# First group of a gated cross-attention kernel: statistics by batch, Wq and Wk in halves, q in pass order, identity products at the start

## Chip, cores and metric

The kernel runs on one core of one Trainium2 chip. The metric is the device time of one execution in microseconds. Three timed runs of the kernel before gave 415.89 (median), 415.56 and 417.08.

## What is computed

Sixteen batches of 112 tokens of width 512 attend to 375 context tokens each and to themselves, through one head of width 512. A feed-forward layer with quantised weights follows. Both results are added to x through tanh gates. Cut to its core:

```python
q = einsum('bsd,ed->bse', layernorm(x), wq)
k = concatenate([ctx, einsum('bsd,ed->bse', layernorm(x), wk)], axis=1)
v = concatenate([ctx, einsum('bsd,ed->bse', layernorm(x), wv)], axis=1)
attn = softmax(einsum('bqd,bkd->bqk', q, k) / sqrt(512))
x = x + tanh(g_xattn) * einsum('bqd,ed->bqe', attn @ v, wo)
h = silu(bitlinear(layernorm(x), w1)) * bitlinear(layernorm(x), w3)
out = x + tanh(g_ffn) * bitlinear(h, w2)
```

## The kernel before

The program is written out by hand for each engine: every engine has its own list of instructions, and semaphores join them. The first half (up to about 250 us) runs over eight groups of two batches each. Tensors in 32-bit floats are split into a high and a low half, and a product is made as three passes, high times high, high times low, low times high (`PASSES`), all summed in one PSUM bank by `products` (line 912). The second half projects the attention's output and runs the feed-forward layer over 14 tiles of 128 tokens.

One group in the first half goes like this. SP loads x, the context as keys (`load_k`, line 209) and as values (`load_v`, line 214), all through one queue in program order, with a wait ahead of each load until its only buffer is free again. VectorE makes the layernorm statistics (`stats`) and, after ScalarE's square root (`std_of`), normalises (`normalise`, lines 617 to 623). TensorE transposes x into PSUM (`transpose_x`), ScalarE copies the high half out (`x_hi`), VectorE subtracts for the low half (`x_lo`). TensorE makes q and k in four parts of 24 products (`qk`, j = 0, 1 for q, 2, 3 for k), then `v` and `scores` for each of the two batches, the transposes of the probabilities, and `values`. High halves of results come from ScalarE, low halves from VectorE.

POOL splits the context: `split` (line 326) makes the high and the low half of the keys, waits until all parts of the projection weights are split (`pw_lo`), and does the same with the values. Batch 0 comes before batch 1; the loads of batch 1 wait for batch 0's splits. TensorE's `scores(g, u)` wait for `k_split[u]`, its `values(g, u)` for `v_split[u]`.

The first group has extra work at its head. Wq comes as two loads (the first and the second half of its output columns, in rows of 256 elements, 1 KB), then the two gate scalars, Wk whole, the first keys, Wv whole, the first values, the next group's x, the second keys (lines 247 to 259). `PW` (line 169) lists the four weight parts. ScalarE makes their high halves (lines 498 to 505), with x's high halves after the first part and q's first part before Wv; VectorE makes the low halves (lines 720 to 728), with x's low halves after the first. TensorE waits for the constants, transposes both batches of x, makes a small product on the gates, and starts `qk(0, (0,))`, which waits for both low halves of x and the first low half of Wq before its first product.

On VectorE, `magnitudes` sums the absolute values of one chunk of feed-forward weights; four chunks are loaded in each of the first three groups, through the same SP queue and two buffers.

## Time and profile before

| | |
|---|---|
| timed runs, median (lowest to highest) | 415.89 us (415.56 to 417.08) |
| the profiled execution's own time | 416.03 us |
| its span | 414.2 us |
| TensorE matmul busy | 393.7 us, 95% of the span |
| VectorE, ScalarE, POOL busy | 240.0, 215.8, 195.4 us |
| DMA | 64.96 MB, 157 GB/s in the mean |

The profile is one execution. Its times are from the span's start. A busy engine in this table says little about a single stage: TensorE's matmuls are pipelined, so the start-to-start distance of two products is the price of one, not the duration printed beside it. A timeline row gives the start, the duration, the line of the kernel and the tiles; brackets name what the engine waited for. `bank` is a PSUM bank, and L915 is the line in `products` that all products come from, so the tiles tell them apart. For the first group the order in time matters more than sums: who was last, for whom.

### The profile page before, as it was taken

To read this page: it belongs to the slowest core of one execution; us is meant where nothing else is said; L and a number is where in the kernel's file an instruction comes from. 1 tells how busy PE (TensorE), PEld (TensorE's weight loads), DVE (VectorE), ACT (ScalarE), POOL (GpSimd) and SP (SyncE) were. 2 spreads that over 40 slices of the span, in tenths; PEclk is the share of its full clock that TensorE was granted. 3 is DMA by queue.
4 is the path that set the end of the run, shared out by engine and by line. 5 is a ranking of instruction groups with operands and counts; after the bars stand their busy time and mean duration, and the time that the engine had idled before them with its cause. 6 is when DMAs were issued, how large, how long until landed. Compare 5 with 4: busy or idle time off the path is not lost.

```text
span 414.2 us, 7221 instructions
## 1 busy us (share of the span) xinstructions
PE 393.7 (95%) x2400; PEld 299.0 (72%) x2400; DVE 240.0 (58%) x494; ACT 215.8 (52%) x313; POOL 195.4 (47%) x134
## 2 busy tenths in 40 slices
PE   2997999999999999999999999999989999999995
PEld 1985978988978978979889878888535555555542
DVE  4568568366235243351441445677687788788774
ACT  4433243253253677778665333221576767777661
POOL 1678684865965846748559400011043323423410
PEclk9999999999999999999999999999999999999999
DMA  7768898693625847867944165452000100100102
GB/s 247 296 223 287 265 323 270 201 349 119 186 86 190 299 162 217 323 206 190 340 153 156 67 168 183 131 174 100 2 2 27 51 25 25 51 25 25 50 0 78
DMA packets 19606, 64.96 MB, mean 157 GB/s; under 512 B 2052, under 2 KB 3076, under 8 KB 19204
## 3 DMA queue, kind: packets, MB, share of 16 engines
q1 hardware_dynamic: 19588, 64.73, 46.3%
q8 instruction: 11, 0.18, 0.2%
q14 instruction: 7, 0.06, 0.0%
HBM read 57.38 MB, written 7.34 MB: 156 GB/s over the span
## 4 chain that ended last, share of the span: by engine, by line
PE 87%; DVE 5%; ACT 2%; issue 2%; DMA 1%; POOL 1%; SPq 0%; POOLq 0%; DVEq 0%; ACTq 0%
PE bank L915 80%; PE bank L955 2%; PE bank L1069 2%; PE bank L972 2%; DMA wraw<-wqT 1%; PE bank L922 1%; DVE hid L789 1%; ACT hid L547 1%; DVE xb L622 1%; DVE hamax L798 1%; PE bank L1080 1%; PE bank L1028 1%; ACT hid L532 1%; POOL hq L362 1%; DVE yb L832 0%
## 5 line engine op out<-in xcount | busy, mean ns | idle before, releaser
L915 PE MATMUL bank<-ffn_ternary,xqT 128*128 128x512 bf16 (+1 forms) x336 | 70.8, 361 | 1.0 <-DVE hid L789 1.0
L362 POOL TENSOR_SCALAR hq<-hid 128x768 bf16<-128x768 f32 (+1 forms) x27 | 20.8, 779 | 85.8 <-ACT hid L547 85.8
L339 POOL TENSOR_TENSOR v_lo<-vraw,v_hi 125x1536 fp32r<-125x1536 f32 x16 | 56.1, 3508 | 1.3
L915 PEld LDWEIGHTS bank<-ffn_ternary,xqT 128*128 128x128 bf16 x336 | 32.2, 98 | 33.8 <-issue 2.4
L332 POOL TENSOR_TENSOR kT_lo<-kraw,kT_hi 128x1500 fp32r<-128x1500 f32 x16 | 50.3, 3141 | 1.3
L337 POOL TENSOR_SCALAR v_hi<-vraw 125x1536 fp32r<-125x1536 f32 x16 | 23.7, 1483 | 38.4 <-PE bank L915 29.2
L330 POOL TENSOR_SCALAR kT_hi<-kraw 128x1500 fp32r<-128x1500 f32 x16 | 25.2, 1577 | 33.9 <-PE bank L915 18.4
L789 DVE SCALAR_TENSOR_TENSOR hid<-bank,xdq,hid 128x512 f32<-128x512 f32 (+1 forms) x42 | 29.4, 703 | 16.4 <-ACT hid L532 15.7
L915 PE MATMUL bank<-xT_hi,wq_hi 128*128 128x224 f32 x128 | 36.8, 288 | 1.7 <-DVE xT_lo L628 1.7
L634 DVE TENSOR_TENSOR qT_lo<-bank,qT_hi 128x448 fp32r<-128x448 f32 x16 | 10.0, 625 | 45.5 <-ACT qT_hi L395 45.4
L915 PE MATMUL bank<-xT_lo,wq_hi 128*128 128x224 f32 x128 | 36.1, 282 | 0.0
L915 PE MATMUL bank<-xT_hi,wq_lo 128*128 128x224 f32 x128 | 36.1, 282 | 0.0
L532 ACT ACTIVATE hid<-bank,xdq 128x512 f32<-128x512 f32 (+1 forms) x42 | 27.0, 645 | 17.4 <-PE bank L915 17.4
L915 PE MATMUL bank<-xT_hi,wk_lo 128*128 128x224 f32 x128 | 35.2, 275 | 0.0
L915 PE MATMUL bank<-xT_hi,wk_hi 128*128 128x224 f32 x128 | 35.1, 275 | 0.0
L915 PE MATMUL bank<-xT_lo,wk_hi 128*128 128x224 f32 x128 | 34.9, 273 | 0.0
L547 ACT ACTIVATE hid<-hid,magic,hmul 128x768 f32<-128x768 f32 (+1 forms) x27 | 24.9, 968 | 13.4 <-DVE hmul L806 13.3
L351 POOL TENSOR_SCALAR xc<-xc,xmul 128x512 f32<-128x512 f32 x14 | 9.7, 692 | 46.3 <-DVE xmul L780 46.3
L915 PE MATMUL bank<-ffn_ternary,hqT 128*128 128x512 bf16 x121 | 27.9, 379 | 0.6 <-ACT hqT L542 0.6
L915 PEld LDWEIGHTS bank<-xT_hi,wq_hi 128*128 128x128 f32 x128 | 25.6, 200 | 2.1 <-DVE xT_lo L628 1.8
L915 PE MATMUL bank<-kT_hi,qT_hi 128*112 128x488 f32 x64 | 25.3, 395 | 1.0 <-issue 1.0
L915 PE MATMUL bank<-v_hi,pT_hi 125*112 125x512 f32 x64 | 25.9, 405 | 0.3 <-DVE wmean L708 0.3
(131 smaller groups left out, 1006.5 us busy)
## 6 DMA issues: line engine op xcount, KB each, us to landing
ffn_raw<-wffn SPq DMA_DIRECT2D x24, 704.0 KB, 6.0
vraw<-ctx SPq DMA_DIRECT2D x16, 768.0 KB, 5.2
kraw<-ctxT SPq DMA_DIRECT2D x16, 750.0 KB, 5.8
xb<-x SPq DMA_DIRECT2D x16, 224.0 KB, 5.7
o_dram<-ob SPq DMA_DIRECT2D x16, 224.0 KB, 5.3
ot<-o_dram SPq DMA_DIRECT2D x14, 256.0 KB, 2.7
x<-x SPq DMA_DIRECT2D x7, 512.0 KB, 3.7
out<-yb SPq DMA_DIRECT2D x14, 256.0 KB, 2.0
```

What stands on the lines that cost most here:

```text
L330: eng.tensor_scalar(kT[HI][:, u, :, 0:KC], kraw[:, :, :], 1.0, 0.0, ALU.mult, ALU.add).then_inc(k_hi[u], 1)
L332: eng.tensor_tensor(kT[LO][:, u, :, 0:KC], kraw[:, :, :], fr(kT[HI][:, u, :, 0:KC]), ALU.subtract).then_inc(k_split[u], 1)
L337: eng.tensor_scalar(vv[HI][0:CK, u, 0:3, :], vraw[0:CK, :, :], 1.0, 0.0, ALU.mult, ALU.add).then_inc(vc_hi[u], 1)
L339: eng.tensor_tensor(vv[LO][0:CK, u, 0:3, :], vraw[0:CK, :, :], fr(vv[HI][0:CK, u, 0:3, :]), ALU.subtract).then_inc(v_split[u], 1)
L351: eng.tensor_scalar(xc[:, u, :], xc[:, u, :], col["xmul"][:, u:u + 1], MAGIC, ALU.mult, ALU.add).then_inc(xr_ok[u], 1)
L362: eng.tensor_scalar(hq[:, u, a], hid[:, u, a], -MAGIC, 1.0, ALU.add, ALU.mult).then_inc(hq_ok[u], 1)
L532: nc.scalar.activation(hid[:, u, c:c + n], a[:, 0:n], ACT.Silu, scale=xdq[:, u, 0:1]).then_inc(silu_ok[u], 1)
L547: nc.scalar.activation(hid[:, u, a], hid[:, u, a], ACT.Identity, bias=magic[:, 0:1], scale=col["hmul"][:, u:u + 1]).then_inc(hr_ok[u], 1)
L634: V.tensor_tensor(qT[LO][:, d, :], two(Q_BANK[j % 2]), fr(qT[HI][:, d, :]), ALU.subtract).then_inc(qk_lo[j % 2], 1)
L789: V.scalar_tensor_tensor(out=hid[:, u, a:a + n], in0=b[:, 0:n], scalar=xdq[:, u, 1:2], in1=hid[:, u, a:a + n], op0=ALU.mult, op1=ALU.mult) ...
L915: ins = nc.tensor.matmul(dst, a, b, start=(n == 0), stop=(n == len(pairs) - 1))
L955: ins = nc.tensor.transpose(PT_BANK[0:CK, c * TQ:(c + 1) * TQ], prob[:, u, c * CK:(c + 1) * CK], ident[0:TQ, 0:TQ])
```

## The change

Only the head of the first group is changed; the later groups run the same instructions as before (a few semaphore counts shift by one).

- Layout: on the host Wq and Wk are laid out so that each half of the output columns is one contiguous block, and each of the two is loaded as two halves of 4 KB per partition. `wraw` is flat, and `raw(n)` views part n. `PW` has five parts now.
- Order of the loads: x, Wq's two halves, Wk's two halves, the gates, Wv, then the first keys and values. The first keys stood ahead of Wv.
- POOL makes the high halves of Wq's two parts, ahead of its first `split`. ScalarE keeps Wk's two and Wv's.
- Statistics of the first two batches go batch by batch (`first_x`, `first_std`): statistics, square root, reciprocal and normalisation have one column each.
- VectorE: x's low halves come ahead of all weight parts. Then the low halves of Wq's two parts and Wk's first, q's first part, Wk's second, q's second part, Wv's.
- TensorE: `first_q(j)` makes both q parts of the first group with the passes as the outer loop: first all four high-high products, then high-low, then low-high, each with a wait for just its operands. The other parts wait for one weight part each.
- TensorE: `keep_clock` issues 32 products of the bf16 identity with itself before the first transposes and 8 after them, into the bank that `values` uses later.
- The product on the gates comes after `first_q(0)`. Two semaphores that nobody waits for are merged.

```diff
-        PW = [(0, slice(0, D // 2)), (0, slice(D // 2, D)), (1, slice(0, D)), (2, slice(0, D))]
+        EARLY, LATE = slice(0, D // 2), slice(D // 2, D)
+        PW = [(0, EARLY), (0, LATE), (1, EARLY), (1, LATE), (2, slice(0, D))]
...
+        def raw(n):
+            i, e = PW[n]
+            a = 0 if e.start == 0 else DC * D // 2
+            w = e.stop - e.start
+            return wraw[:, i, a:a + DC * w].rearrange("p (c e) -> p c e", e=w)
...
-            for n, e in enumerate((slice(0, D // 2), slice(D // 2, D))):
-                eng.dma_start(wraw[:, 0, :, e], wqT[:, :, e]).then_inc(pw_in[n], 16)
+            for n in range(4):
+                eng.dma_start(raw(n), (wqT, wkT)[n // 2][n % 2, :, :, :]).then_inc(pw_in[n], 16)
...
-            eng.dma_start(wraw[:, 1, :, :], wkT).then_inc(pw_in[2], 16)
+            eng.dma_start(raw(4), wvT).then_inc(pw_in[4], 16)
             load_k(0, 0)
-            eng.dma_start(wraw[:, 2, :, :], wvT).then_inc(pw_in[3], 16)
             load_v(0, 0)
...
+            for n in range(2):
+                eng.wait_ge(pw_in[n], 16)
+                eng.sem_inc(go, 1)
+                eng.tensor_scalar(wsp[0][HI][:, :, PW[n][1]], raw(n), 1.0, 0.0, ALU.mult, ALU.add).then_inc(wq_hi, 1)
             for u in range(2):
                 split(0, u)
...
+            def first_std(u):
+                act.wait_ge(mv_ok, u + 1)
+                nc.scalar.activation(std[:, u:u + 1], mv[:, u, 1:2], ACT.Sqrt, bias=epsc[0:TQ, 0:1]).then_inc(std_ok, 1)
...
-            std_of(0)
-            for n, (i, e) in enumerate(PW):
-                if n == 3:
+            for u in range(2):
+                first_std(u)
+            for u in range(2):
+                x_hi(0, u)
+            for n in range(2, len(PW)):
+                if n == 4:
                     qk(0, 0)
                 act.wait_ge(pw_in[n], 16)
-                nc.scalar.copy(wsp[i][HI][:, :, e], wraw[:, i, :, e]).then_inc(pw_hi, 1)
-                if n == 0:
-                    x_hi(0, 0)
-                    x_hi(0, 1)
+                nc.scalar.copy(wsp[PW[n][0]][HI][:, :, PW[n][1]], raw(n)).then_inc(pw_hi, 1)
...
+            def first_x():
+                for u in range(2):
+                    dve.wait_ge(x_in[u], 16)
+                    V.bn_stats(bn[:, u, :], xb[:, u, :]).then_inc(bn_ok[u], 1)
+                    dve.wait_ge(bn_ok[u], 1)
+                    V.bn_aggr(mv[:, u, :], bn[:, u, :]).then_inc(mv_ok, 1)
+                for u in range(2):
+                    dve.wait_ge(std_ok, u + 1)
+                    V.reciprocal(rstd[:, u:u + 1], std[:, u:u + 1]).then_inc(rstd_ok, 1)
+                    dve.wait_ge(rstd_ok, u + 1)
+                    V.tensor_scalar(xb[:, u, :], xb[:, u, :], mv[:, u, 0:1], rstd[:, u:u + 1],
+                                    ALU.subtract, ALU.mult).then_inc(xn_ok[u], 1)
+                for u in range(2):
+                    x_lo(0, u)
+
+            def w_lo(n):
+                if n < 2:
+                    dve.wait_ge(wq_hi, n + 1)
+                else:
+                    dve.wait_ge(pw_hi, n - 1)
+                w, e = wsp[PW[n][0]], PW[n][1]
+                V.tensor_tensor(w[LO][:, :, e], raw(n), fr(w[HI][:, :, e]), ALU.subtract).then_inc(pw_lo, 1)
...
-            stats(0)
-            normalise(0)
-            for n, (i, e) in enumerate(PW):
-                if n == 3:
-                    qk(0, 0)
-                    qk(0, 1)
-                dve.wait_ge(pw_hi, n + 1)
-                V.tensor_tensor(wsp[i][LO][:, :, e], wraw[:, i, :, e], fr(wsp[i][HI][:, :, e]), ALU.subtract).then_inc(pw_lo, 1)
-                if n == 0:
-                    x_lo(0, 0)
-                    x_lo(0, 1)
+            first_x()
+            for n in range(3):
+                w_lo(n)
+            qk(0, 0)
+            w_lo(3)
+            qk(0, 1)
+            w_lo(4)
             group(0, w=True, first=True)
...
+            def first_q(j):
+                w = wsp[0]
+                for e in range(2):
+                    o = 2 * j + e
+                    for n, (a, b) in enumerate(((HI, HI), (HI, LO), (LO, HI))):
+                        if n == 0:
+                            pe.wait_ge(wq_hi, j + 1)
+                            for s in xT_hi:
+                                pe.wait_ge(s, 1)
+                        elif n == 1:
+                            for s in xT_lo:
+                                pe.wait_ge(s, 1)
+                        else:
+                            pe.wait_ge(pw_lo, j + 1)
+                        for c in range(DC):
+                            ins = nc.tensor.matmul(Q_BANK[j][:, e * 2 * TQ:(e + 1) * 2 * TQ], w[a][:, c, o * P:(o + 1) * P],
+                                                   xT[b][:, c, :], start=(n == 0 and c == 0), stop=(n == 2 and c == DC - 1))
+                ins.then_inc(qk_mm[j], 1)
+
+            def keep_clock(n):
+                for _ in range(n):
+                    nc.tensor.matmul(AV_BANK[:, 0:P], identb[:, :], identb[:, :], start=True, stop=True)
...
             pe.wait_ge(consts, 11)
+            keep_clock(WARM[0])
             transpose_x(0, 0)
             transpose_x(0, 1)
+            keep_clock(WARM[1])
+            first_q(0)
             pe.wait_ge(g_in, 32)
             nc.tensor.matmul(AV_BANK[:, 0:2], ones[0:1, :], gin[0:1, :], start=True, stop=True).then_inc(sum_mm, 1)
-            qk(0, (0,))
             group(0, first=True)
```

## Rows read from the trace of the kernel before

**Rows 1.** The page, part 4: the chain that ended last, shares by engine

```profile
PE 87%; DVE 5%; ACT 2%; issue 2%; DMA 1%; POOL 1%; SPq 0%; POOLq 0%; DVEq 0%; ACTq 0%
```

**Rows 2.** Chain in order of time: start us, us, engine tile line

```profile
8.62 1.23 DVE wq_lo L725
9.85 1.07 DVE xT_lo L628 x2
...
11.01 21.54 PE bank L915 x132
32.58 0.59 ACT v_hi L404
33.19 0.69 DVE v_lo L642
...
33.99 3.66 DVE xb L622
37.70 1.06 PE bank L922 x8
...
58.42 1.02 issue
```

**Rows 3.** Timeline, TensorE: start us, us, line, output<-weights,moving

```profile
12.19 0.41 PE L915 MATMUL bank<-xT_hi,wq_lo 128*128 128x224 f32 x1
12.40 0.41 PE L915 MATMUL bank<-xT_hi,wq_hi 128*128 128x224 f32 x1
...
16.36 0.28 PE L915 MATMUL bank<-xT_hi,wq_lo 128*128 128x224 f32 x1
16.47 0.28 PE L915 MATMUL bank<-xT_hi,wq_hi 128*128 128x224 f32 x1
...
24.18 0.39 PE L915 MATMUL bank<-wv_hi,xT_hi 128*112 128x512 f32 x1
...
26.95 0.38 PE L915 MATMUL bank<-kT_hi,qT_hi 128*112 128x488 f32 x1
...
29.59 0.39 PE L915 MATMUL bank<-wv_hi,xT_hi 128*112 128x512 f32 x1
...
32.73 0.46 PE L915 MATMUL bank<-kT_hi,qT_hi 128*112 128x488 f32 x1
```

**Rows 4.** Timeline of POOL; in brackets idle time before and its releaser

```profile
1.95 0.29 POOL L323 TENSOR_SCALAR_AFFINE_SELECT identb<-identb 128x128 bf16<-128x128 bf16 x1
13.40 3.48 POOL L330 TENSOR_SCALAR kT_hi<-kraw 128x1500 fp32r<-128x1500 f32 x1 [11.16 <-DMA kraw<-ctxT]
...
27.68 1.44 POOL L330 TENSOR_SCALAR kT_hi<-kraw 128x1500 fp32r<-128x1500 f32 x1
29.20 3.14 POOL L332 TENSOR_TENSOR kT_lo<-kraw,kT_hi 128x1500 fp32r<-128x1500 f32 x1
32.33 1.49 POOL L337 TENSOR_SCALAR v_hi<-vraw 125x1536 fp32r<-125x1536 f32 x1
33.90 3.46 POOL L339 TENSOR_TENSOR v_lo<-vraw,v_hi 125x1536 fp32r<-125x1536 f32 x1
```

**Rows 5.** Timeline of VectorE

```profile
13.29 2.29 DVE L725 TENSOR_TENSOR wk_lo<-wraw,wk_hi 128x2048 fp32r<-128x2048 f32 x1 [1.25 <-ACT wk_hi L502]
...
20.12 2.28 DVE L725 TENSOR_TENSOR wv_lo<-wraw,wv_hi 128x2048 fp32r<-128x2048 f32 x1
...
55.15 1.62 DVE L661 TENSOR_REDUCE wabs<-ffn_raw 128x1408 f32 x1 [3.61 <-DMA ffn_raw<-wffn]
```

**Rows 6.** Windows: stretch us, busy by engine, PEclk, DMA share, GB/s

```profile
3.50:4.50 1.00, 0.00 (x0) 0.00 (x0) 0.64 (x2) 0.00 (x0) 0.00 (x0) 1.00 0.78 159
4.50:6.50 2.00, 0.00 (x0) 0.00 (x0) 1.54 (x6) 0.30 (x1) 0.00 (x0) 1.00 0.88 273
9.00:16.00 7.00, 5.28 (x25) 5.23 (x25) 5.33 (x5) 3.29 (x4) 2.60 (x1) 1.00 1.00 421
```

**Rows 7.** Tile xb up to 75 us: duration ns min/median/max

```profile
L622 DVE TENSOR_SCALAR xb<-xb,mv,rstd x6: 532/542/3651, 6.0 to 67.4; 112x512 f32<-112x512 f32 x6
```

More of the change, by code:

```diff
@@ L27 @@
 NW = float(F * D)
+WARM = (32, 8)
 HCH = [(0, 512), (512, 512), (1024, 384)]
@@ L104, in flamingo_kernel @@
         sb("skip_vraw", [P, 3, D], fp32, start)
-        wraw = sb("wraw", [P, 3, DC, D], fp32, start)
+        wraw = sb("wraw", [P, 3, DC * D], fp32, start)
         start.close()
@@ L135, in flamingo_kernel @@
         g_in, sum_mm, gates_ok = sem("g_in"), sem("sum_mm"), sem("gates_ok")
-        pw_in, pw_hi, pw_lo = sems("pw_in", 4), sem("pw_hi"), sem("pw_lo")
+        pw_in, wq_hi, pw_hi, pw_lo = sems("pw_in", 5), sem("wq_hi"), sem("pw_hi"), sem("pw_lo")
         x_in, bn_ok, mv_ok = sems("x_in"), sems("bn_ok"), sem("mv_ok")
@@ L150, in flamingo_kernel @@
         wo_in, wo_hi_ok, wo_lo_ok = sem("wo_in"), sem("wo_hi_ok"), sem("wo_lo_ok")
-        pool_go, dve_go = sem("pool_go"), sem("dve_go")
+        go = sem("go")
         ot_in, x1_in = sems("ot_in"), sem("x1_in")
@@ L328, in split @@
                 eng.wait_ge(s_mm[u], g)
-                eng.sem_inc(pool_go, 1)
+                eng.sem_inc(go, 1)
                 eng.tensor_scalar(kT[HI][:, u, :, 0:KC], kraw[:, :, :], 1.0, 0.0, ALU.mult, ALU.add).then_inc(k_hi[u], 1)
@@ L335, in split @@
                 eng.wait_ge(av_mm[u], g)
-                eng.sem_inc(pool_go, 1)
+                eng.sem_inc(go, 1)
                 eng.tensor_scalar(vv[HI][0:CK, u, 0:3, :], vraw[0:CK, :, :], 1.0, 0.0, ALU.mult, ALU.add).then_inc(vc_hi[u], 1)
@@ L349, in quant_x @@
                 eng.wait_ge(xmul_ok[u], i + 1)
-                eng.sem_inc(pool_go, 1)
+                eng.sem_inc(go, 1)
                 eng.tensor_scalar(xc[:, u, :], xc[:, u, :], col["xmul"][:, u:u + 1], MAGIC, ALU.mult, ALU.add).then_inc(xr_ok[u], 1)
@@ L353, in quant_x @@
                 eng.wait_ge(xq_mm[u], i)
-                eng.sem_inc(pool_go, 1)
+                eng.sem_inc(go, 1)
                 eng.tensor_scalar(xq[:, u, :], xc[:, u, :], -MAGIC, 1.0, ALU.add, ALU.mult).then_inc(xq_ok[u], 1)
@@ L360, in quant_h @@
                     eng.wait_ge(h_mm[u], i)
-                    eng.sem_inc(pool_go, 1)
+                    eng.sem_inc(go, 1)
                     eng.tensor_scalar(hq[:, u, a], hid[:, u, a], -MAGIC, 1.0, ALU.add, ALU.mult).then_inc(hq_ok[u], 1)
@@ L613, in stats @@
                     dve.wait_ge(bn_ok[u], g + 1)
-                    dve.sem_inc(dve_go, 1)
+                    dve.sem_inc(go, 1)
                     V.bn_aggr(mv[:, u, :], bn[:, u, :]).then_inc(mv_ok, 1)
             def normalise(g):
-                dve.wait_ge(std_ok, g + 1)
+                dve.wait_ge(std_ok, g + 2)
                 V.reciprocal(rstd[:, :], std[:, :]).then_inc(rstd_ok, 1)
-                dve.wait_ge(rstd_ok, g + 1)
+                dve.wait_ge(rstd_ok, g + 2)
                 for u in range(2):
@@ L928, in qk @@
                 for j in js:
-                    pe.wait_ge(pw_lo, min(j + 1, 3))
+                    pe.wait_ge(pw_lo, j + 1)
                     pe.wait_ge(qk_lo[j % 2], 2 * g + j // 2)
@@ L936, in qk @@
                     ins.then_inc(qk_mm[j % 2], 1)
+            def first_q(j):
[11 more added lines that the diff above has]
+                        else:
+                            pe.wait_ge(pw_lo, j + 1)
+                        for c in range(DC):
[5 more added lines that the diff above has]
+                    nc.tensor.matmul(AV_BANK[:, 0:P], identb[:, :], identb[:, :], start=True, stop=True)
             def v(g, u):
@@ L982, in group @@
             def group(g, first=False, scales=False, last=False):
-                qk(g, (1, 2, 3))
+                if first:
+                    first_q(1)
+                    qk(g, (2, 3))
+                else:
+                    qk(g, (1, 2, 3))
                 v(g, 0)
@@ L1147, in chunks, with halves @@
         return np.ascontiguousarray(w.T.reshape(w.shape[1] // P, P, w.shape[0]).transpose(1, 0, 2))
+    def halves(w):
+        return np.ascontiguousarray(chunks(w).reshape(P, DC, 2, D // 2).transpose(2, 0, 1, 3))
     c = np.asarray(ctx_2048)
@@ L1159 @@
         "g_ffn": np.ascontiguousarray(g_ffn),
-        "wqT": chunks(L0_xattn_wq), "wkT": chunks(L0_xattn_wk), "wvT": chunks(L0_xattn_wv), "woT": chunks(L0_xattn_wo),
+        "wqT": halves(L0_xattn_wq), "wkT": halves(L0_xattn_wk), "wvT": chunks(L0_xattn_wv), "woT": chunks(L0_xattn_wo),
         "wffn": np.ascontiguousarray(ffn),
```

1 line of the change is left out of this document (added).

## The prediction

> **What bounds the kernel now.** I read the chain of waits first: TensorE holds 87% of it [rows 1]. What is won in the first group therefore stays won if TensorE is the last to be late afterwards. So I read the same chain in order of time up to 60 us [rows 2]. The reader is to see four things. TensorE's products begin at 11.01 us, behind a Wq subtraction and two x subtractions on VectorE. From there it runs without a gap to the end of the second batch's scores, 32.73 + 2.7 = 35.4 [rows 3]. Then comes a hole up to 37.70, in which VectorE's `normalise` (3.66 us) is on the chain. And there is a second hole of 1.02 us at 58.42.
>
> TensorE's own order [rows 3] gives its prices. Its products of 224 columns start 0.21 us apart at 12 us and 0.11 apart at 16.4. Every product up to 15.8 us has the slow pace, while the granted clock is printed as 1.00 in all stretches [rows 6]. I take the two paces for the levels of 1.2 and 2.4 GHz; before the rise the engine had run gaplessly from 11.01. Between 11.0 and 15.8 there are some 23 products (4.8 us at 0.21), nearly all of `qk` part 0, and each could be 0.1 us shorter. A `qk` part is 24 products, 2.67 us at the fast pace; `v` takes 2.77 (24.18 to 26.95), `scores` 2.64 (26.95 to 29.59).
>
> Third I read POOL [rows 4]. It is the second bound: its k split of batch 1 ends at 29.20 + 3.14 = 32.34, and TensorE's `scores(0,1)` start at 32.73 with only four transposes (0.4) between, so this wait is already nearly the last one. After that `v_lo` starts at 33.90, `normalise` asks at 33.99, and it takes 3.65 us where its median is 0.54 [rows 7]. It ends 0.28 after `v_lo` (37.36): it was shut out. The other way round, POOL's `kT_hi` took 3.48 us in place of 1.44 beside VectorE's `wk_lo` at 13.29 [rows 4, 5].
>
> **The change, part by part.** The sum goes against the profiled execution: 416.03 us, a span of 414.2 and 1.8 around it; the median of the runs, 415.89, is 0.14 lower.
>
> Loads. Before, Wq comes in rows of 1 KB: the stretch from 4.5 to 6.5 us, where hardly anything else moves, has 273 GB/s, the one from 9 to 16, with long rows, 421 [rows 6]. Its 1.05 MB thus cost 3.8 us, where 2.5 would do. From 3.5 to 4.5 the rate is only 159, which may be the same cost or the ramp of a start. So the layout wins 1.3 us, at most 2.0 (0.6 more for the slow stretch), for all that is queued behind on SP. But k's first load is moved behind Wv, 1.05 MB, 2.5 us. It was there at 13.4; now 13.4 [rows 4] + 2.5 - (1.3 to 2.0), that is 13.9 to 14.6. I take 14.0, as an uninterrupted stream of long rows is what the later stretch shows. The gates' two loads move behind Wk's halves; TensorE now asks for them only after `first_q(0)`, so they cost nothing. SP issues one load more, in time where it waits for nothing.
>
> The Trainium skill, page "DMA: Bandwidth & Descriptors", section Specifications, speaks against this gain: it calls 512 B the smallest transfer for line rate, so rows of 1 KB would already have it. The trace differs (273 against 421 GB/s); by the rule the layout would win nothing, and k would land at 15.9.
>
> Statistics batch by batch: VectorE gains a reciprocal of one column and waits for its own results, ScalarE a second square root of one column. Batch 0 of x is ready some 0.1 earlier, batch 1 some 0.1 later. ScalarE loses the two Wq copies, the first of which ran ahead of its x copies. POOL takes them: 1024 elements at the rate of `kT_hi` (1500 in 1.44) make 0.98 each. If one of them meets `normalise`, batch 1 comes 0.5 to 1.2 later; I take 0.5. Batch 1 is then normalised at 7.6, and the x halves stand at about 9.3 (transposes 0.5, ScalarE's copy 0.5, VectorE's subtraction 0.6), not at 10.9.
>
> `first_q` in pass order starts with the high halves at about 8.7 and needs Wq's low half only as its third pass. VectorE: x subtractions to 9.3, `w_lo(0)` 1.2 [rows 2], 10.5. From there 4 + 12 products remain, 1.8 us at the fast pace: `first_q(0)` ends at 12.3 in place of 16.2, a gain of 3.9; `first_q(1)` at 15.0.
>
> Identity products: 32 at 128 columns. By the slow pace (0.21 for 224) that is 0.12 each, 3.9 us from 2.3 us on, when POOL has made the identity [rows 4], so until 6.2; x is not there before 6.4, its first batch is normalised from 6.0 on now [rows 7]. Eight more, 0.5 to 1.0, lie in the wait for ScalarE's x copies. Their own cost is nothing; without that cover it would be these 0.5 to 1.0. Whether they raise the clock no row shows; between nothing and 0.1 us on each of 23 products lies the bound, 0 to 2.3 us. I take the rise before `first_q`, since the engine is then busy for almost as long as it was before the rise at 15.8.
>
> **What comes next is POOL.** With the above, TensorE ends `qk` at 20.4, `v(0,0)` 23.2, `scores(0,0)` 25.9, `v(0,1)` 28.6, and asks for `scores(0,1)` at 29.0. But POOL and VectorE exclude each other in the splits. In turn: `w_lo(3)` until 14.8, `kT_hi` 1.44, `w_lo(4)` 2.28 [rows 5], `kT_lo` 3.14, `v_hi` and `v_lo` 5.1 (this needs all of `pw_lo`), `kT_hi` and `kT_lo` of batch 1 4.7: 31.5. That is 0.9 before 32.34, and `scores(0,1)` start at 31.5, 1.2 before 32.73. So of 3.9 won at the front 2.7 are given back in a new wait.
>
> The rows show POOL waiting for VectorE's subtraction and `normalise` for POOL; none shows VectorE's subtraction of two SBUF tensors arriving while POOL works. The Trainium skill, page "SBUF — State Buffer", section "SBUF: two separate sides", says that a shared port pair is held for the whole instruction in this case too. If they overlapped freely, k's second split would end at 28.2, `normalise` would meet `v_lo` at 30.2, and the gain at that place would be 4.0, close to the sum that follows.
>
> The hole before the transposes. `normalise(1)` follows `v(0,1)`'s low half on VectorE: 28.6 + 0.6 (ScalarE's high half) + 0.7 [rows 2] + 0.3 (the reciprocal and the steps between engines) = 30.2. It now asks while `kT_lo` holds (28.4 to 31.5), ahead of POOL's next instruction, so it gets in at 31.5, with its second half at the latest between `v_hi` and `v_lo`, done by 33.9. `scores(0,1)` end at 34.2, and no hole is left: `values(0,0)` at 35.0 in place of 38.76 [rows 2]. That is 3.7 in all, of which 2.5 is the hole.
>
> The second hole: VectorE's `magnitudes` waited 3.61 us for an ffn load at 55.15 [rows 5], and the last k half, which the scores need, is queued behind it. Its load is issued when `magnitudes(0,2)` is done, which moves by 3.7; the k load ahead of it by only 0.9. It lands 4 to 5 us earlier: 0 to 1.0 more, I take 0.4. From there on POOL waits for TensorE. Sum 1.2 + 2.5 + 0.4 = 4.1: **411.9 us**, by its own bounds (k's landing 13.9 to 14.6, second hole) 411.0 to 413.0.
>
> **Rivals.** (A) The order is lost. `w_lo(4)` and `kT_lo` ask within 0.1 us of each other (16.3). If POOL comes first, `w_lo(4)` ends at 21.6, `v(0,0)` waits for it, and `normalise` asks at 31.5, just when POOL turns to `v_hi`; its second half then stands behind `v_lo` until 37.1. `values(0,0)` at 37.6: 1.1 won, 414.9. For it: the margin is smaller than my landing times are sure. Against: `first_q(1)` would have to be late.
>
> (B) The identity products don't raise the clock. Then `first_q(0)` ends at 14.6 (24 at 0.21 from 9.4), `w_lo(3)` meets `kT_lo`, `pw_lo` is complete at 22.6 as before (22.4), k's second split ends at 32.35 and `normalise` comes late: 0.3 won, 415.7. For it: the gaps between 6 and 9 us.
>
> (C) Slower: k's load behind Wv makes POOL the whole bound. From its landing POOL needs 1.44 + 2.28 + 3.14 + 5.1 + 4.7 = 16.7; landing after 15.7 puts the second split later than now, and `normalise` behind POOL's whole row, as now. At a landing of 16.5 that is 0.8 lost, 416.8; 17.8 would be needed for 2.1. By the Trainium skill's rule on short rows (the page on DMA above) it would be 15.9, 416.2. For it: 1.05 MB ahead of it is certain, the gain from layout is not.
>
> **How the numbers follow.** A measurement of this kernel can tell about 0.5%, 2.1 us, from no change. Chances: forecast 0.47, (A) 0.23, (B) 0.18, (C) 0.12. The range from 410.9 to 416.4 takes in the forecast's bounds, (A), (B) and the mild part of (C), and leaves some 0.15. Below 413.9 lie the forecast and a little of (A) where both halves of `normalise` slip in: 0.50. Above 418 only the far end of (C), 0.05. Within: 0.45.
>
> **What would show it.** Right: products 0.11 us apart from the first of `first_q(0)`; `kraw` landing near 14; TensorE idle some 2.5 us before `scores(0,1)`; `normalise(1)` done by 34 with no hole before its transposes. Wrong: a slow pace after 10 us (B); a `normalise` of 3 us or more (A); POOL idle until 16 (C); or no idle time at `scores(0,1)`, which would say that POOL and VectorE don't exclude each other as I hold, and the time could then be under 411.

## The result and the profile after

The kernel after takes 414.54 us (median of 20 runs, 412.74 to 416.38), the kernel before in the same set of runs 415.89 (20 runs, 414.39 to 418.24): ratio 0.996, interval 0.9942 to 0.9977. That is 1.35 us less where 4.1 was forecast. The interval leaves out 1, so the kernel after is faster, but by less than the 0.5% that the prediction took as the least to be told. The profiled execution took 413.85 us, with a span of 412.0.

TensorE's timeline after, to be read beside [rows 3]:

```profile
2.30 3.59 PE L993 MATMUL bank<-identb 128*128 128x128 bf16 x32 [2.30 <-POOL identb L330]
6.12 1.26 PE L956 MATMUL bank<-ident,xb 112*128 112x112 f32 x8 [0.23 <-DVE xb L650]
...
8.23 0.71 PE L987 MATMUL bank<-xT_hi,wq_hi 128*128 128x224 f32 x4 [0.41 <-POOL wq_hi L351]
8.78 0.65 PE L987 MATMUL bank<-xT_lo,wq_hi 128*128 128x224 f32 x4
10.52 0.70 PE L987 MATMUL bank<-xT_hi,wq_lo 128*128 128x224 f32 x4 [1.09 <-DVE wq_lo L661]
...
12.49 0.38 PE L1078 MATMUL bank<-gin,ones 1*128 1x2 f32 x2
...
32.21 0.44 PE L949 MATMUL bank<-kT_hi,qT_hi 128*112 128x488 f32 x1 [1.26 <-POOL kT_lo L339]
...
34.94 0.55 PE L956 MATMUL bank<-ident,xb 112*128 112x112 f32 x4
37.32 0.60 PE L956 MATMUL bank<-ident,xb 112*128 112x112 f32 x4 [1.83 <-DVE xb L637]
37.90 0.46 PE L949 MATMUL bank<-v_hi,pT_hi 125*112 125x512 f32 x1
```

The front is as forecast: four products take 0.45 us (11.50 to 11.95), 0.11 each, from the start, and `first_q(0)` ends at 12.4. Then most of it is lost: `scores(0,1)` start 0.52 earlier than before, and `values(0,0)` at 37.90 0.83 earlier. (Below, an engine "asks" when it is ready to start an instruction, whether or not another holds it up.) POOL and VectorE show where (their timelines, to [rows 4, 5]):

```profile
15.22 1.45 POOL L337 TENSOR_SCALAR kT_hi<-kraw 128x1500 fp32r<-128x1500 f32 x1 [5.83 <-DMA kraw<-ctxT]
16.75 3.13 POOL L339 TENSOR_TENSOR kT_lo<-kraw,kT_hi 128x1500 fp32r<-128x1500 f32 x1
...
28.84 3.12 POOL L339 TENSOR_TENSOR kT_lo<-kraw,kT_hi 128x1500 fp32r<-128x1500 f32 x1
31.92 1.48 POOL L344 TENSOR_SCALAR v_hi<-vraw 125x1536 fp32r<-125x1536 f32 x1
33.48 3.50 POOL L346 TENSOR_TENSOR v_lo<-vraw,v_hi 125x1536 fp32r<-125x1536 f32 x1
```

```profile
8.52 3.08 DVE L661 TENSOR_TENSOR wq_lo<-wraw,wq_hi 128x1024 fp32r<-128x1024 f32 x2
...
16.89 5.14 DVE L661 TENSOR_TENSOR wv_lo<-wraw,wv_hi 128x2048 fp32r<-128x2048 f32 x1
...
31.98 5.29 DVE L637 TENSOR_SCALAR xb<-xb,mv,rstd 112x512 f32<-112x512 f32 x2
```

`wv_lo` asked 0.14 after POOL's `kT_lo` had begun and ended at 22.03, 2.15 after it; alone it takes 2.28 [rows 5]. `normalise(1)` asked 0.06 after `v_hi`. Both stood behind POOL: rival (A), by its own two steps. The windows, in the columns of [rows 6]:

```profile
4.50:6.50 2.00, 1.77 (x18) 1.51 (x15) 1.89 (x7) 0.59 (x2) 0.00 (x0) 1.00 0.97 348
9.00:16.00 7.00, 5.91 (x50) 5.59 (x50) 5.49 (x5) 4.76 (x5) 1.17 (x2) 1.00 1.02 413
```

The rate between 4.5 and 6.5 rose from 273 to 348, yet the keys landed at 15.22, not at 14.0. And 273 is one execution's number: the kernel before, in rows of 1 KB as well, has 334, 327 and 329 in e9, e13 and e14 below, and the kernel after 281 in e1.

This table is the thread of all that follows. It gives, from each profiled execution, when POOL took up the first keys and when TensorE began at five places (batches as in `scores(g, u)`); then the execution's time, the median of the kernel, and the median of the kernel before in the same set of runs. From `scores(2,0)` on, before and after need the same time (416.03 - 88.25 = 327.8, 413.85 - 86.19 = 327.7), and so do most others (327.6 to 327.8), so what counts for the first group is that column. Seven need more: e6 and e12 0.5, e2, e4 and e16 1.6, e18 3.8, e17 10. In e2, e4, e16 and e18 the granted clock fell to 0.50 between 302 and 312 us, far behind the change (shown at e4), so compare their profiled times with care. One of e1's 12 runs (419.57) was in a slower state and is left out of its ratio and of the means below.

| | keys | scores (0,1) | values (0,0) | scores (1,0) | scores (1,1) | scores (2,0) | profiled | median | before |
|---|---|---|---|---|---|---|---|---|---|
| before | 13.40 | 32.73 | 38.73 | 59.43 | 65.28 | 88.25 | 416.03 | 415.89 | |
| after | 15.22 | 32.21 | 37.90 | 57.42 | 63.21 | 86.19 | 413.85 | 414.54 | 415.89 |
| e1 | 15.69 | 32.17 | 35.60 | 55.26 | 62.47 | 85.98 | 413.68 | 414.58 | 416.15 |
| e2 | 16.44 | 32.90 | 37.76 | 57.45 | 63.91 | 87.05 | 416.36 | 414.87 | 416.15 |
| e3 | 15.85 | 32.45 | 37.42 | 56.95 | 63.33 | 86.47 | 414.04 | 413.96 | 416.15 |
| e4 | 15.53 | 34.38 | 40.20 | 59.73 | 65.52 | 88.68 | 417.94 | 416.03 | 416.15 |
| e5 | 12.86 | 30.70 | 36.46 | 55.98 | 61.77 | 84.74 | 412.43 | 414.46 | 415.93 |
| e6 | 15.71 | 32.20 | 35.62 | 56.81 | 62.66 | 85.64 | 413.87 | 414.79 | 415.93 |
| e7 | 15.77 | 32.23 | 35.66 | 55.20 | 60.99 | 85.66 | 413.39 | 414.23 | 415.93 |
| e8 | 16.61 | 33.06 | 38.07 | 57.60 | 63.57 | 86.73 | 414.30 | 414.32 | 415.93 |
| e9 | 13.30 | 32.68 | 38.70 | 58.22 | 64.01 | 87.19 | 414.83 | 416.28 | 415.93 |
| e10 | 13.12 | 30.95 | 34.36 | 53.91 | 60.78 | 83.95 | 411.57 | 413.86 | 415.93 |
| e11 | 13.06 | 30.91 | 34.32 | 53.86 | 59.65 | 84.30 | 412.11 | 414.10 | 415.93 |
| e12 | 16.16 | 32.62 | 36.04 | 55.56 | 61.35 | 86.69 | 414.97 | 415.33 | 415.93 |
| e13 | 13.18 | 32.28 | 35.70 | 56.84 | 64.68 | 87.81 | 415.64 | 416.19 | 416.19 |
| e14 | 13.57 | 33.02 | 40.11 | 61.21 | 66.99 | 89.96 | 417.61 | 416.19 | 416.19 |
| e15 | 15.79 | 32.27 | 37.27 | 56.80 | 62.59 | 85.56 | 413.18 | 414.43 | 416.19 |
| e16 | 13.47 | 31.32 | 34.75 | 54.28 | 60.06 | 83.98 | 413.23 | 411.48 | 416.19 |
| e17 | 12.90 | 30.74 | 34.15 | 56.80 | 64.18 | 95.63 | 433.54 | 432.08 | 416.76 |
| e18 | 12.81 | 30.64 | 34.06 | 53.66 | 59.45 | 82.42 | 413.91 | 413.90 | 416.76 |

### The profile page after: what moved, and what is told of

Its sections match the earlier page's. It is cut to its first block, busy times and chain, and to the rows that moved or that the text cites. A ratio compares the mean times of both kernels' runs of the same rounds, so it can differ in the third digit from the quotient of the medians.

```text
span 412.0 us, 7302 instructions
## 1 busy us (share of the span) xinstructions
PE 394.2 (96%) x2426; PEld 300.0 (73%) x2440; DVE 245.0 (59%) x496; ACT 215.0 (52%) x313; POOL 195.5 (47%) x136
## 4 chain that ended last, share of the span: by engine, by line
PE 86%; DVE 7%; issue 3%; ACT 2%; POOL 1%; DMA 1%; POOLq 0%; DVEq 0%; ACTq 0%
PE bank L949 77%; PE bank L1012 2%; PE bank L1132 2%; PE bank L1029 2%; PE bank L956 1%; DVE wv_lo L661 1%; PE bank L987 1%; DVE hid L823 1%; ACT hid L562 1%; DVE xb L637 1%; DVE hamax L832 1%; PE bank L1143 1%; PE bank L1091 1%; DMA xb<-x 1%; ACT hid L547 1%
## 5 line engine op out<-in xcount | busy, mean ns | idle before, releaser
L823 DVE SCALAR_TENSOR_TENSOR hid<-bank,xdq,hid 128x512 f32<-128x512 f32 (+1 forms) x42 | 29.4, 703 | 16.4 <-ACT hid L547 15.7
L337 POOL TENSOR_SCALAR kT_hi<-kraw 128x1500 fp32r<-128x1500 f32 x16 | 23.2, 1448 | 27.1 <-PE bank L949 19.9
L949 PE MATMUL bank<-xT_hi,wq_hi 128*128 128x224 f32 x112 | 31.2, 278 | 0.0
L949 PE MATMUL bank<-xT_hi,wq_lo 128*128 128x224 f32 x112 | 30.7, 274 | 0.0
L949 PE MATMUL bank<-xT_lo,wq_hi 128*128 128x224 f32 x112 | 30.7, 274 | 0.0
L949 PE MATMUL bank<-ffn_ternary,hqT 128*128 128x512 bf16 x110 | 25.5, 379 | 1.3 <-ACT hqT L557 0.8
L949 PE MATMUL bank<-wv_hi,xT_hi 128*112 128x512 f32 x64 | 25.3, 395 | 1.0 <-DVE wv_lo L661 1.0
```

Source lines behind the costliest of these rows:

```text
L337: eng.tensor_scalar(kT[HI][:, u, :, 0:KC], kraw[:, :, :], 1.0, 0.0, ALU.mult, ALU.add).then_inc(k_hi[u], 1)
L823: V.scalar_tensor_tensor(out=hid[:, u, a:a + n], in0=b[:, 0:n], scalar=xdq[:, u, 1:2], in1=hid[:, u, a:a + n], op0=ALU.mult, op1=ALU.mult) ...
L949: ins = nc.tensor.matmul(dst, a, b, start=(n == 0), stop=(n == len(pairs) - 1))
```

## The experiments

The first theory was that the front's gain is real and is lost in the order of POOL and VectorE; the rivals were that the gain is the clock alone, and that the later keys or POOL's chain take it. After the first runs came a third: the second group gives it back. "The good order" is the one in which `normalise(1)` gets through ahead of POOL's `v_lo`.

**e1: the kernel after, unchanged.**

> The changed kernel itself, for a second profile and as the base of the three others. Theory O (order): POOL and VectorE exclude each other; in the profiled execution w_lo(4) asked 0.14 us after kT_lo and normalise(1) 0.06 us after v_hi, so both lost. If such small margins decide, another execution may fall the other way: then normalise(1) is done by 34, the hole of 1.8 us before the transposes is absent, and the time is 411 to 412.5; with the same order it is 413.9 to 415. Rival L (loads): the order repeats, and the spread of the times has another cause.

Median 414.58, ratio 0.9947 (0.9924 to 0.9971). In this execution the order fell the other way, as forecast (VectorE's timeline):

```profile
16.60 2.68 DVE L661 TENSOR_TENSOR wv_lo<-wraw,wv_hi 128x2048 fp32r<-128x2048 f32 x1
...
30.39 3.43 DVE L637 TENSOR_SCALAR xb<-xb,mv,rstd 112x512 f32<-112x512 f32 x2
```

`wv_lo` is first, `normalise(1)` gets its second half in before `v_lo`, `values(0,0)` come at 35.60, 3.1 earlier than before, and `scores(1,0)` 4.2, as much as the whole forecast. But `scores(2,0)` are only 0.21 earlier than in the profile after, and the time is 413.68, where 411 to 412.5 was expected. Between `scores(1,0)` and `scores(1,1)` this execution needs 7.21 us, that of after 5.79. The same engine, later:

```profile
58.19 1.62 DVE L699 TENSOR_REDUCE wabs<-ffn_raw 128x1408 f32 x1 [3.04 <-DMA ffn_raw<-wffn]
59.73 0.68 DVE L680 TENSOR_TENSOR v_lo<-bank,v_hi 112x512 fp32r<-112x512 f32 x1
60.33 0.66 DVE L685 TENSOR_REDUCE rowmax<-bank 112x1 f32<-112x487 f32 x1
```

`magnitudes` waits for an ffn chunk, and the row maxima, which TensorE needs, are queued behind it. So the order varies between executions of one kernel, and the good one is worth little. In the profiles of e7 and e15, whose first group is the same, it fell well too.

**e2: POOL's v split of batch 1 waits for `normalise(1)`.**

```diff
                 eng.wait_ge(pw_lo, len(PW))
+                if isinstance(g, int) and u == 1:
+                    eng.wait_ge(xn_ok[1], 2)
```

> The changed kernel, but POOL's v split of batch 1 in the first group waits until normalise(1) is done. Theory O: normalise takes 1.0 us after kT_lo's end, no hole before the transposes of x (1.8 us and the 0.6 of the second four gone), values(0,0) some 2.4 us earlier; POOL's v_lo ends 1.1 later, which has 5 us of slack before values(0,1). 2.0 to 2.5 us faster than the changed kernel. Rival L: what follows is held by loads that wait for POOL (k and v of the next group), so the hole comes back in the second group: under 0.7 us.

414.87, ratio 0.9964 (0.9934 to 0.9994). `normalise(1)` took 2.26, and the hole is gone, but TensorE waited 3.40 us for `scores(0,1)`, and then (windows):

```profile
34.00:36.00 2.00, 2.00 (x7) 1.48 (x6) 0.00 (x0) 0.00 (x0) 1.92 (x2) 0.50 0.86 355
```

The granted clock is 0.50, the 1.2 GHz level; these scores took 4.16 us where after they took 2.73 (32.21 to 34.94). The median is no lower than that of e1, which leaves rival L (under 0.7 us).

**e3: Wv's low half ahead of q's second low half.**

```diff
             w_lo(3)
-            qk(0, 1)
             w_lo(4)
+            qk(0, 1)
```

> The changed kernel, but on VectorE w_lo(4) goes ahead of q's second low half. Theory O: w_lo(4) asks at about 15.1, beside kT_hi, and is done by 17.4 or 18.9, ahead of kT_lo; v(0,0) follows qk without the gap of 1.0 us, normalise(1) asks at 30.3 to 30.8 while kT_lo holds, gets in first and is done by 34: no hole. 2.0 to 2.5 us faster than the changed kernel, or 3.5 if w_lo(4) is ahead of kT_hi too. Rival P (POOL alone): POOL's splits end no earlier, normalise's second half is shut out by v_lo all the same, and the gain is under 0.7.

413.96, ratio 0.9954 (0.9924 to 0.9985). `wv_lo` ended at 18.02, but POOL's `kT_hi` now stood behind it for 3.48, and `scores(0,1)` came no earlier, as rival P said. After a wait of 2.2 the clock was 0.50 between 34 and 36 again.

**e4: no identity products.**

```diff
-WARM = (32, 8)
+WARM = (0, 0)
```

> The changed kernel without the 40 identity products. Theory O: products are 0.21 us apart until about 14 to 16 us, first_q(0) ends some 1.8 us later, first_q(1) 1.5 to 2.5 later; but kT_lo has the port by then as before, w_lo(4) ends at 22 all the same, and scores(0,1) wait for POOL at 32: within 0.5 us of the changed kernel. Rival C (clock): the clock is where the measured gain comes from, and without the products the time is 1.3 to 2 us longer.

416.03, ratio 1.000 (0.9972 to 1.0027): nothing is left of the gain, and the first theory's "within 0.5 us" fell; rival C held (1.5 us above e1). TensorE's timeline:

```profile
8.31 1.19 PE L987 MATMUL bank<-xT_hi,wq_hi 128*128 128x224 f32 x4 [0.72 <-POOL wq_hi L351]
...
18.56 1.05 PE L987 MATMUL bank<-xT_lo,wq_hi 128*128 128x224 f32 x4
19.41 1.05 PE L987 MATMUL bank<-xT_hi,wq_lo 128*128 128x224 f32 x4
```

Four products take 0.85 (0.21 each) until 20.7. What is needed earlier is made slower. The profiled execution, 417.94, also lost 1.6 us in the second half, to a fall of the clock (windows):

```profile
308.00:310.00 2.00, 2.00 (x6) 0.73 (x5) 1.58 (x8) 1.69 (x2) 0.45 (x1) 0.50 0.02 4
```

**e5: the first keys ahead of Wv again.**

```diff
-            eng.dma_start(raw(4), wvT).then_inc(pw_in[4], 16)
             load_k(0, 0)
+            eng.dma_start(raw(4), wvT).then_inc(pw_in[4], 16)
```

> The changed kernel with one part undone: the first keys are loaded ahead of Wv again. Theory W (waits): what TensorE wins at the front it now waits for POOL ahead of scores(0,1), for 1.3 to 4 us, and where this wait is long its clock falls to half for about 3.4 us; the late keys make that wait. With the keys at 12.7 instead of 15.2, kT_hi starts at 12.8, kT_lo is done by 18, POOL's v split starts when w_lo(4) is done (19 to 20), k's second split ends near 29.5 instead of 32, and scores(0,1) wait for less than 1 us. 1 to 2 us faster than the changed kernel; normalise(1) can still be shut out by v_lo. Rival D (data): Wv then lands 2 us later, w_lo(4) and with it v(0,0) too, and the total stays within 0.5 us.

414.46, ratio 0.9961 (0.9944 to 0.9979), as after, so rival D's number by the median. The profiled execution says more: `scores(0,1)` came 1.5 earlier than after, and although `normalise(1)` asked 0.44 after the second split's end and took 4.95 behind POOL, `values(0,0)`, `scores(1,0)` and `scores(2,0)` were all 1.4 to 1.5 earlier too, and the time 1.42 lower (412.43), as theory W had it. Earlier keys are kept through the second group. The median doesn't show it: ten of the 13 runs have a mean granted clock of 0.996 or less (414.69 in the mean), the three others, the profiled one among them, 0.999 or more (413.37).

**e6: e2's wait, and 40 identity products ahead of `scores(0,1)`.**

```diff
                 transpose_p(g, 0)
+                if first:
+                    keep_clock(40, Q_BANK[0])
                 scores(g, 1)
```

> The changed kernel, POOL's second v split waits for normalise(1) (as in e2_norm_first), and 40 identity products stand in TensorE's wait ahead of scores(0,1). Theory W: the clock no longer falls there, scores(0,1) take 2.7 us in every execution, values(0,0) start by 36, and executions with a mean granted clock under 0.995 become rare; 1.5 to 2.5 us faster than e2_norm_first and 1 to 2 than the changed kernel. Rival L (loads): TensorE's earlier arrival is taken back in the second group, where magnitudes wait for feed-forward weights; within 0.7 us of the changed kernel.

414.79, ratio 0.9975 (0.9952 to 0.9998). The clock held (mean granted clock 0.999 or more in 10 of 12 runs; 2 of 12 in e2), `values(0,0)` came at 35.62; by `scores(2,0)` only 0.55 of the 2.3 was left. Rival L (within 0.7 us of the changed kernel) held.

**e7: the sums of the second and third group as late as in the first.** `magnitudes(g, 0)` to `(g, 3)` stand after `v(g, 0)`, after x's low halves and at the group's end.

> The changed kernel, but in groups 1 and 2 magnitudes stand where they stand in group 0 (after the row maxima, after x's low halves, and two at the group's end), so that VectorE reaches the k halves, row maxima and normalise without waiting for feed-forward weights. Theory W: these waits bind only in executions with a good order in the first group (there scores(1,1) start 1.4 us late); 0.3 to 1.0 us faster than the changed kernel in the median, up to 1.5 in the best executions. Rival L: they are what takes most of the gain back; 1.5 to 2.5 us faster.

414.23, ratio 0.9967 (0.9946 to 0.9988). `scores(1,1)` come 5.79 after `scores(1,0)`: that wait is gone. But now `normalise(2)` meets POOL (3.27), and `scores(2,0)` are at 85.66. The median is 0.3 below after, too little to tell.

**e8: Wq and Wk in rows of 1 KB, all else as after.**

```diff
-eng.dma_start(raw(n), (wqT, wkT)[n // 2][n % 2, :, :, :])
+eng.dma_start(raw(n), (wqT, wkT)[n // 2][:, :, PW[n][1]])
```

> The changed kernel with one part undone: the weights' layout in memory is the old one, so the four loads of Wq and Wk have rows of 1 KB. Theory W: Wq and Wk take 1.3 us longer each 1 MB, the keys land at 17 to 18 instead of 15.2, POOL's second k split ends 1 to 2 us later: 0.5 to 2 us slower than the changed kernel. Rival D: POOL waits for w_lo(4) anyway, so nothing changes beyond 0.4 us.

The host lays the weights out as before, too. 414.32, ratio 0.9961 (0.9943 to 0.998): the layout is worth nothing that these runs can tell, as rival D said. The keys came at 16.61; in the nine kernels with the new layout and this order of loads between 15.22 and 16.44, in the middle 15.77.

**e9: the kernel before, with the identity products.** `keep_clock(32)` ahead of the transposes, `keep_clock(8)` after them.

> The kernel before with nothing but the 32 + 8 identity products added at the same places. Theory W (the clock is the whole gain, since POOL's splits set scores(0,1) in either layout): q's products still begin at about 11.0 but stand 0.11 apart from the first, its parts end 2.3 earlier, v(0,0) waits for Wv's low half at 22.4, POOL's second k split still ends at 32.3, scores(0,1) at 32.7, and normalise(1) now asks at about 32.3, where it may fall ahead of POOL's v_hi: values(0,0) 36.0 to 38.2, 413.9 to 415.3, as far below 415.9 as the whole change. Rival R (the statistics, the layout and the pass order are needed too, or the pace falls again in the wait from 6.4 to 11.0): 415.6 to 416.2.

416.28, ratio 1.0015 (0.9993 to 1.0037). Theory W falls, rival R holds within 0.1 us. Windows and timeline of TensorE:

```profile
8.00:12.00 4.00, 1.99 (x13) 1.82 (x11) 3.42 (x4) 2.62 (x5) 0.00 (x0) 0.70 1.01 418
12.00:16.00 4.00, 4.00 (x21) 4.00 (x21) 2.29 (x1) 1.20 (x2) 2.70 (x1) 0.50 1.00 420
```

```profile
10.52 0.53 PE L915 MATMUL bank<-xT_hi,wq_hi 128*128 128x224 f32 x1 [2.02 <-DVE xT_lo L628]
...
15.96 0.41 PE L915 MATMUL bank<-xT_lo,wq_hi 128*128 128x224 f32 x1
```

The clock was raised, and after a wait of 2.02 us it was at 0.50: products stood 0.21 apart until 16.4, as before. With e4 this is the clearest result: neither the rearranged front nor the identity products give a gain that can be told alone; together they give the 1.35. Which parts of the front are needed was not taken apart further than in e5 and e8.

**e10: e5 and e2 together. e11: e10 and e7.**

> The kernel after with keys loaded ahead of Wv, and POOL's v split of batch 1 made to wait for normalise(1). Theory O (order and POOL's chain are what the front's gain is lost to): keys at 12.9, second k split ends at 30.4, scores(0,1) 30.7 with under 1 us of wait, so the clock holds; normalise(1) 2.3 to 3.5 and done by 32.5, values(0,0) 34.2 (37.9 in the kernel after), second group's first scores 54.6 to 55.3, third group's 84.0 to 84.7: 411.8 to 412.6. Rival G (what is won ahead of the second group is taken back in it by the waits for ffn weights and by normalise(2) behind POOL): values(0,0) 34.2 as well, but the third group's first scores at 85.6, 413.5 to 414.5.

> As the last one, and the second and third group's absolute sums moved as late as in the first group. Theory G (VectorE stands in the second group's waits for ffn weights while row maxima and v's low halves queue behind it): second group's second scores at 59.7 to 60.3, normalise(2) no more than 1.5, third group's first scores 83.7 to 84.3, 411.4 to 412.2, and lower than without the move by 0.5 to 1. Rival P (the late place only hands the wait to POOL, as where it was tried alone: normalise(2) was 3.27 there and the third group came at 85.66): third group at 84.7 to 85.6, 412.6 to 413.8, no lower than without the move.

e10: 413.86, ratio 0.9949 (0.9924 to 0.9975); e11: 414.10, 0.9954 (0.993 to 0.9978). TensorE's wait for `scores(0,1)` is 0.79 in e10, and its profiled execution takes 411.57, the size of the forecast; `scores(1,0)` are 5.5 earlier than before, `scores(2,0)` 4.3, more than in any run so far. By the median, though, it is the 413.5 to 414.5 of rival G. e11 does what e7 did: `scores(1,1)` 1.13 earlier, `normalise(2)` 3.24, nothing won, as rival P said.

**e12: e6 with half of each ffn chunk loaded in the second and third group.**

> The kernel with POOL's wait for normalise(1) and the 40 identity products ahead of scores(0,1), and of each ffn chunk of the second and third group only the left 704 columns loaded (the sums run over the whole buffer, so half of what they add is the chunk before it: the scales are not the reference's). Theory G (the second group's loss is these loads' landing): VectorE's waits for ffn weights near 51 and 58 us fall from 2.5 and 3.0 to under 1, second group's first scores 54.8 to 55.4 where they stood at 56.81, third group's 83.9 to 84.5 where they stood at 85.64, 412.2 to 412.8. Rival P (POOL's splits hold the second group: k's last half stands between VectorE and POOL): third group's first scores stay at 85.4 to 85.8, 413.7 to 414.2.

415.33, ratio 0.9978 (0.9951 to 1.0006). Inconclusive, and neither theory's numbers: VectorE still waited 2.00, 0.97 and 2.69 us for chunks. `scores(1,0)` came 1.25 earlier than in e6, the keys 0.45 later, and halving the chunks did not take the waits away.

**e13: the kernel before with e2's wait.**

> The kernel before with one wait added: POOL's v split of the second batch waits for normalise(1). It prices the order alone, without the front. Theory O (the hole ahead of the second group's transposes is the order of normalise(1) and v_lo, and closing it is worth what it measures): normalise asks at 33.99, POOL is idle from 32.34, so it takes 1.1 and ends at 35.1; scores(0,1) end at 35.4, no hole, values(0,0) at 36.4 in place of 38.7; POOL's v split starts 2.8 later and its next k split with it (42.8 to 45.8), 413.6 to 414.6. Rival G (POOL's delay is paid for in the second group): second group's first scores 58.4 to 59.4 as before, 415.5 to 416.3.

416.19, ratio 1.0008 (0.998 to 1.0036). Nothing won, as rival G said: `values(0,0)` come 3.0 earlier, `scores(2,0)` only 0.44. VectorE's timeline has the giving back:

```profile
60.40 1.62 DVE L663 TENSOR_REDUCE wabs<-ffn_raw 128x1408 f32 x1 [3.67 <-DMA ffn_raw<-wffn]
```

**e14, e15, e16: before, after and e10 with 16 columns of each ffn chunk in the second and third group.**

```diff
-group(g, (4 * g, 2 * g))
+group(g, (4 * g, 2 * g, 16))   # columns loaded by load_w and summed by magnitudes
```

> The kernel before; of the ffn chunks of the second and third group only 16 columns are loaded and summed (the scales are not the reference's). It is the base of the next two. Theory G (ffn loads and their sums take time from the second group only where something arrives early there): the hole of 1.0 at 58.4 goes, little else, third group's first scores at 86.9 to 87.4, 414.4 to 415.0. Rival N (these sums cost each version alike): 413.0 to 414.0.

> The kernel after with the same cut in the second and third group. Theory G: executions in which normalise(1) comes ahead of v_lo now keep what they win (the third group's first scores 83.9 to 84.3, 411.6 to 412.2), those in which it comes behind stay at 86.0 to 86.2 (413.7); median 412.3 to 413.2, below the last kernel by about 2 or more, where the whole kernels differ by 1.35. Rival N: the same distance of 1.2 to 1.5 as between the whole kernels.

> Keys ahead of Wv and POOL's wait for normalise(1), with the same cut in the second and third group. Theory G: second group's first scores at 53.9 as without the cut, second ones at 59.4 (60.78 without it), third group's first scores at 82.7 (83.95 without it), so 410.2 to 410.8 where the clock holds; median 411.0 to 412.2, some 3 below the base of this cut, where without it the distance was 2.1. Rival N (POOL's splits hold the second group): third group's first scores 83.5 to 84.2, distance to the base 1.8 to 2.3.

Medians 416.19, 414.43 and 411.48; ratios 0.9985 (0.9962 to 1.0008), 0.9955 (0.993 to 0.9979) and 0.9893 (0.9858 to 0.9927). Without most of this work (and so with other scales than the reference's) before and after stay where they were; both theories for e14 had it faster. The version with forced order is 4.71 us below its base where with the work it was 2.07.

That can't be put down to what the second group takes back. The profile of e16 has `scores(2,0)` at 83.98, as in e10, and not at the 82.7 of theory G: `normalise(2)` took 2.50 behind POOL again (1.46 in e10). What differs is the clock: in e16 it held in six of eight runs (mean granted clock 0.999 or more, 411.28 in the mean), in e14 in one of 12 (414.12). At that level the distance is 2.8, with this one run as its base, and for e10 2.0 (412.55 against 414.57 for the kernel before in the same set), so by that some 0.8 of the 2.6 us goes with the ffn work directly; whether the work also makes the clock fall is not shown.

One such fall is in the profile of e14, whose first group is that of the kernel before: the clock is 0.57 from 40 to 44 us, and `scores(2,0)` come 1.7 later than before. e15 missed its number: 1.76 to the base, not 2 or more. Its order was the good one, but it waited 3.04 us for `scores(0,1)`, and the clock fell:

```profile
34.00:36.00 2.00, 2.00 (x7) 1.50 (x6) 0.52 (x2) 0.00 (x0) 2.00 (x1) 0.50 0.97 396
```

**e17: e10 with the wait for `normalise` in the first three groups. e18: e17 and e7.**

```diff
+            split(0, 0)
+            split(0, 1, True)
+            with eng.Fori(1, 3) as g:
+                split(g, 0)
+                split(g, 1, True)      # eng.wait_ge(xn_ok[1], g + 2)
```

> Keys ahead of Wv, and POOL's v split of the second batch waits for normalise in each of the first three groups, not in the first alone; the ffn work is whole. Theory G (the second group loses at VectorE's waits for ffn chunks, which delay the row maxima; the order of normalise(2) is not what holds it): as with the wait in the first group alone, second group's second scores at 60.8, third group's first scores 83.9 to 84.2, 411.5 to 411.9 where the clock holds. Rival P (normalise behind POOL's split in the second group is a loss of its own): third group's first scores under 83.6, 411.2 or less.

> As the last one, with the absolute sums of the second and third group moved as late as in the first. Alone the move brought the second group's second scores to 59.65 and lost it again to normalise(2) of 3.24 behind POOL. Theory G with the order forced in each group: second scores at 59.7, normalise(2) no more than 1.5, third group's first scores 82.7 to 83.3, 410.3 to 411.0 where the clock holds, median 0.6 or more below the last kernel. Rival P (POOL's delayed v split moves its next k split, and the loss with it): third group's first scores 83.9 to 84.5, no lower than the last kernel.

e17: 432.08, ratio 1.0355 (1.0329 to 1.0381); both theories missed. POOL's timeline, then in the same columns that of e18:

```profile
66.67 1.49 POOL L346 TENSOR_SCALAR v_hi<-vraw 125x1536 fp32r<-125x1536 f32 x1 [12.74 <-DVE xb L642]
```

```profile
61.93 1.49 POOL L346 TENSOR_SCALAR v_hi<-vraw 125x1536 fp32r<-125x1536 f32 x1 [7.96 <-DVE xb L642]
```

In e17 `normalise(2)` stands behind three `magnitudes`, so POOL was idle 12.74 us, with its next k split behind that. With the sums late (e18) POOL can afford its 7.96: 413.90 in six runs, ratio 0.9908 (0.9879 to 0.9937), an interval below that of the kernel after. That ratio leans on its base, which was 416.76 in this set; the median itself is only 0.64 below after. `scores(2,0)` are 5.8 earlier than before, the earliest of all. Its profiled execution loses 3.8 us later and misses the 410.3 to 411.0 (TensorE's timeline in the fourth group):

```profile
121.44 1.06 PE L957 MATMUL bank<-ident,xb 112*128 112x112 f32 x8 [1.59 <-DVE xb L642]
```

`normalise(4)` is late behind POOL, and between 302 and 308 us the granted clock fell to 0.50.

## Why the prediction was wrong

- **Front: right.** `first_q(0)` ended at 12.4 (12.3 forecast). Not foreseen: POOL's copy of Wq (8.35 to 9.40) shut out VectorE's `wq_lo`, not `normalise`; the two parts took 3.08, and TensorE waited 1.09 for them.
- **Clock: right.** Rival (B) left 0.3 us to a kernel without the raised clock, and e4 has 0.1 (416.03 against 416.15). Not foreseen was that the raised clock must outlast the wait ahead of `first_q`: it did after 0.4 to 1.2 us in most profiles, but fell in that wait in e9 (2.02 us), and around its end in e16 (1.20 us).
- **Keys' landing: mis-sized.** The step "the layout wins 1.3, at most 2.0" put it at 14.0; in the middle it was 15.77. Keys ahead of Wv landed at 12.81 to 13.47 with the new layout and at 13.18 to 13.57 with the old: the layout wins some 0.4, by e8 0.8, and the move behind Wv costs near 2.8, not 2.5. The 1.3 came from one window of one execution: between 4.5 and 6.5 us rows of 1 KB have 273 to 334 GB/s in five profiles, rows of 4 KB 281 to 369 in 15. The rule of the Trainium skill, page "DMA: Bandwidth & Descriptors", section Specifications, gave 15.9. The landing agrees with it, though partly because the two small errors, of the layout and of the move, cancel.
- **POOL and VectorE exclude each other: right.** `wv_lo` ends 2.15 after `kT_lo`, `normalise(1)` 0.29 after `v_lo`. The Trainium skill's page "SBUF — State Buffer", section "SBUF: two separate sides", says so of the shared port pair, and these rows agree with it. `scores(0,1)` came at 32.21, 0.7 after the forecast, as the keys were late: 0.5 won, not 1.2.
- **The term of 2.5 for the hole: the step that failed.** It measured 0.3 in the profile after (0.83 - 0.52), and it failed in two ways. The order was open: the asking engines were 0.14 and 0.06 us apart in after, and it fell the other way in e1. And where it falls well or is forced, 2.3 to 3.0 us are won at `values(0,0)`, of which 0.2 to 0.6 is left at `scores(2,0)` (e1 and e6 against after, e13 against before). The prediction closed with POOL waiting for TensorE from there on; the runs show VectorE and POOL in the second group just in time: the ffn chunks and their sums ahead of the row maxima, then `normalise(2)`. e7 and e11 show the handing on: with the sums late the first wait is gone, and `normalise(2)` meets POOL instead. The gain of earlier keys was not given back so: 1.45 of 2.36 us is left at `scores(2,0)` in e5 against after, 2.03 of 2.57 in e10 against e1. Why these pass is not shown.
- **The second hole: 0.4 forecast.** From `values(0,0)` to `scores(1,0)` after needs 19.52, before 20.70: 1.2 won, more than at any other place. But e9, with the order of before, has 19.52 too, so it is not surely the change's.
- **Rivals.** (A) described the order of the profiled execution (`values(0,0)` at 37.90 where it had 37.6). Its 414.9 is near the median, but by luck: that execution took 413.85, as the second hole went as well. (B) gave 415.7 for a kernel whose clock stays low; e4 has 416.03. Of (C) only the late keys came.

What stays open is how the median's 1.35 comes about, as the trace shows the place for the profiled executions alone. The mean granted clock of the timed runs says where to look. The kernel before has 0.999 or more in 30 of 144 runs (those beside e1 to e18), which take 414.7 us in the mean, the others 416.5. The kernel after (with e1) has it in 8 of 31, which take 414.0, the others 414.4. So most of the gain lies in runs in which the clock fell somewhere. And the sum went against a profiled execution of 416.03 with its clock at 1.000, one of the slowest of its kind (414.0 to 416.07): the 2.2 us between the two profiles are more than the change is worth.

## What to carry to other kernels

Follow a gain to the place from which two executions run in step, and ask at each stage who was just in time there: removing one wait in a balanced kernel can hand the time to the next engine, as the forced order did here, while the earlier keys were kept in the profiles. Where two engines exclude each other and ask within 0.2 us, forecast both orders, and force the one that is wanted only where the waiting engine has slack (e18), or it costs 15 us (e17). A change that makes an engine ready early should be priced with its clock: the wait that it opens can cost over 1 us at the lower level (4.16 for 2.73 in e2). Before a sum goes against one profile, see where that execution stands among the timed runs, and compare runs of like clock.
